# Householder reduction on one core: six small operations move from VectorE to ScalarE and GpSimd, and the orthogonal matrix is updated in each step

## The diff under test

In the step, the signed unit column SE goes to ScalarE; the masked old column ACM, the shift TT, the corrected first entry of the row, and the product of mask, first entry and tau (FM, now in two operations) go to GpSimd; VectorE takes the dot product before the scaled first entry. ScalarE copies the first entry of the row out together with the squared norm. The tree that built `qT` in `bands_stage` and its constants are taken out. In its place each step has one more matmul of v with QT, a scaled copy of the result on ScalarE, and a 128 x 128 subtraction on GpSimd.

```diff
 G (GpSimd)
-            (block_pairs: 8 memsets and 14 affine_selects for the tree)
+            G.tensor_copy(QT[:].rearrange("p (r a) -> p r a", r=4),
+                          c["ident"][:].rearrange("p (a r) -> p r a", r=4)).then_inc(basis_ready, 1)
+            for k in range(STEPS):
+                pool.wait_ge(updated, k + 1)
+                G.tensor_tensor(ACM, lap[:, first:first + 1], below[:, first:first + 1],
+                                ALU.mult).then_inc(old_column_ready, 1)
+                pool.wait_ge(norm_ready, k + 1)
+                pool.wait_ge(sign_ready, k + 1)
+                G.tensor_tensor(TT, SG, NR, ALU.mult).then_inc(shift_ready, 1)
+                pool.wait_ge(shift_ready, k + 1)
+                pool.wait_ge(rows_ready, k + 1)
+                G.tensor_tensor(vb0, vb0, TT, ALU.add).then_inc(first_entry_ready, 1)
+                pool.wait_ge(first_entry_ready, k + 1)
+                G.tensor_tensor(FIRST_MASKED, mask2, vb0, ALU.mult).then_inc(first_masked_ready, 1)
+                pool.wait_ge(first_masked_ready, k + 1)
+                pool.wait_ge(tau_ready, k + 1)
+                G.tensor_tensor(FM, FIRST_MASKED, W.taus[:, k:k + 1], ALU.mult).then_inc(factor_ready, 1)
+                pool.wait_ge(basis_ready, k + 1)
+                pool.wait_ge(basis_change_ready, k + 1)
+                G.tensor_tensor(QT[:], QT[:], change[k % 2][:], ALU.subtract).then_inc(basis_ready, 1)
 TensorE, after the two matmuls of v
+                pe.wait_ge(basis_ready, k + 1)
+                MM(q_rows[:, 0:P], v.to_broadcast([P, P]), QT[:], start=True, stop=True).then_inc(basis_product_ready, 1)
 ScalarE
                 A(SX, spread[:, k + 1:k + 2], ACT.Sign, bias=tiny[:, 0:1]).then_inc(column_signs_ready, 1)
+                act.wait_ge(column_signs_ready, k + 1)
+                A(SE, c["ident"][:, k + 1:k + 2], ACT.Copy, scale=SX).then_inc(unit_ready, 1)
                 act.wait_ge(spread_ready, k + 1)
                 A(NR, ps_x[:, 0:1], ACT.Sqrt).then_inc(norm_ready, 1)
                 A(SG, ps_x[:, 1:2], ACT.Sign, bias=tiny[:, 0:1]).then_inc(sign_ready, 1)
-                A(N2, ps_x[:, 0:1], ACT.Identity, bias=tiny[:, 1:2]).then_inc(norm2_ready, 1)
+                A(s[:, 9:11], ps_x[:, 0:2], ACT.Identity, bias=tiny[:, 1:2]).then_inc(norm2_ready, 1)
                 A(rows[k % 2][:, 0:n], ps_x[:, 1:1 + n], ACT.Copy).then_inc(rows_ready, 1)
 ...
                 A(VS, VS2, ACT.Copy, scale=2.0).then_inc(scaled_ready, 1)
+                act.wait_ge(basis_product_ready, k + 1)
+                act.wait_ge(scaled_ready, k + 1)
+                if k > 1:
+                    act.wait_ge(basis_ready, k)
+                A(change[k % 2][:], q_rows[:, 0:P], ACT.Copy, scale=VS).then_inc(basis_change_ready, 1)
 VectorE
-                dve.wait_ge(column_signs_ready, k + 1)
-                se = done(V.tensor_scalar(SE, c["ident"][:, first:first + 1], SX, None, ALU.mult))
-                own(se - 1)
-                acm = done(V.tensor_tensor(ACM, lap[:, first:first + 1], mask, ALU.mult))
-                own(se)
+                dve.wait_ge(unit_ready, k + 1)
                 dve.wait_ge(norm_ready, k + 1)
                 V.scalar_tensor_tensor(v, SE, NR, x, ALU.mult, ALU.add).then_inc(reflector_ready, 1)
                 dve.wait_ge(sign_ready, k + 1)
-                tt2 = done(V.tensor_scalar(TT2, SG, NR, 2.0, ALU.mult, ALU.mult))
-                tt = done(V.tensor_scalar(TT, SG, NR, None, ALU.mult))
+                done(V.tensor_scalar(TT2, SG, NR, 2.0, ALU.mult, ALU.mult))
                 dve.wait_ge(norm2_ready, k + 1)
-                both = done(V.scalar_tensor_tensor(SUM, NR, NR, N2, ALU.mult, ALU.add))
-                own(both)
-                dve.wait_ge(rows_ready, k + 1)
-                pr = done(V.scalar_tensor_tensor(PR, vb0, TT2, SUM, ALU.mult, ALU.add))
-                own(pr)
-                first_entry = done(V.tensor_tensor(vb0, vb0, TT, ALU.add))
+                own(done(V.scalar_tensor_tensor(SUM, NR, NR, N2, ALU.mult, ALU.add)))
+                own(done(V.scalar_tensor_tensor(PR, FIRST, TT2, SUM, ALU.mult, ALU.add)))
                 V.reciprocal(tau2, PR).then_inc(tau_ready, 1)
-                own(first_entry)
-                dve.wait_ge(tau_ready, k + 1)
-                fm = done(V.tensor_scalar(FM, mask2, tau2, vb0, ALU.mult, ALU.mult))
-                tv = done(V.tensor_scalar(TV, vb0, tau2, None, ALU.mult))
+                dve.wait_ge(first_entry_ready, k + 1)
                 dve.wait_ge(product_ready, k + 1)
                 dot = done(V.tensor_tensor_reduce(out=junk[:, 0:n], in0=av_rows[:, 0:n], in1=vb[:, 0:n], ...,
                                                   accum_out=KD2))
+                dve.wait_ge(tau_ready, k + 1)
+                tv = done(V.tensor_scalar(TV, vb[:, 0:1], tau2, None, ALU.mult))
+                own(tv)
+                hh = done(V.scalar_tensor_tensor(HH, KD2, TV, av_rows[:, 0:1], ALU.mult, ALU.subtract))
                 dve.wait_ge(column_product_ready, k + 1)
-                own(fm)
+                dve.wait_ge(old_column_ready, k + 1)
+                dve.wait_ge(factor_ready, k + 1)
                 tneg = done(V.scalar_tensor_tensor(TNEG, av, FM, ACM, ALU.mult, ALU.subtract))
-                own(dot)
-                hh = done(V.scalar_tensor_tensor(HH, KD2, TV, av_rows[:, 0:1], ALU.mult, ALU.subtract))
-                own(hh)
+                own(tneg)
                 (next column, matrix update as before; the last operation now increments `updated`)
 bands_stage
-            (the tree on TensorE, ScalarE and GpSimd that built qT; the work on the bands stays)
```

More of the change, by code:

```diff
@@ L198, in done @@
         return self.n
-LEVELS = 7
 class Reflectors:
@@ L211, in __init__, with reduction_stage @@
         self.V, self.taus = t.sb("columns", [P, P]), t.sb("taus", [P, P])
-        self.pairs = t.sb("block_pairs", [P, LEVELS, P])
-def reduction_stage(nc, c, lap, W):
+def reduction_stage(nc, c, lap, W, QT):
     with ExitStack() as ctx:
@@ L231, in reduction_stage @@
         rows = [t.sb(f"reflector_rows{n}", [P, P]) for n in range(2)]
+        change = [t.sb(f"basis_change{n}", [P, P]) for n in range(2)]
         s = t.sb("reflector_scalars", [P, 16])
-        SG, NR, SE, TT, TT2, PR, KD2, HH, N2, SUM, TV = (s[:, i:i + 1] for i in range(11))
-        columns = t.sb("reflector_columns", [P, 9])
-        ACM, FM, VTM, VS, VS2, TNEG, U, U2, SX = (columns[:, i:i + 1] for i in range(9))
+        SG, NR, TT, TT2, PR, KD2, HH, SUM, TV, N2, FIRST = (s[:, i:i + 1] for i in range(11))
+        columns = t.sb("reflector_columns", [P, 12])
+        SE, ACM, FIRST_MASKED, FM, VTM, VS, VS2, TNEG, U, U2, SX = (columns[:, i:i + 1] for i in range(11))
         ps_x = t.psum("ps_x", [P, 512])
@@ L238, in reduction_stage @@
         av = t.psum("ps_av", [P, 512])[:, 0:1]
+        q_rows = t.psum("ps_basis_rows", [P, 512])
         set_up = t.sem("constants_set")
@@ L244, in reduction_stage @@
         column_signs_ready = t.sem("column_signs_ready")
+        unit_ready = t.sem("signed_unit_column_ready")
         sign_ready = t.sem("sign_ready")
         norm_ready = t.sem("norm_ready")
+        norm2_ready = t.sem("norm_squared_ready")
         rows_ready = t.sem("rows_ready")
-        norm2_ready = t.sem("norm_squared_ready")
+        shift_ready = t.sem("first_entry_shift_ready")
+        first_entry_ready = t.sem("first_entry_ready")
+        first_masked_ready = t.sem("masked_first_entry_ready")
+        factor_ready = t.sem("masked_factor_ready")
+        old_column_ready = t.sem("old_column_ready")
         tau_ready = t.sem("half_tau_ready")
@@ L255, in reduction_stage @@
         column_product_ready = t.sem("column_product_ready")
-        pairs_ready = t.sem("block_pairs_ready")
+        updated = t.sem("matrix_updated")
+        basis_product_ready = t.sem("basis_product_ready")
+        basis_change_ready = t.sem("basis_change_ready")
+        basis_ready = t.sem("basis_ready")
         links = Links(t.sem("chain"))
@@ L272, in _ @@
             G.memset(W.taus[:], 0.0).then_inc(cleared, 1)
[L275 to L292, removed]
@@ new lines, in _ @@
+            G.tensor_copy(QT[:].rearrange("p (r a) -> p r a", r=4),
+                          c["ident"][:].rearrange("p (a r) -> p r a", r=4)).then_inc(basis_ready, 1)
+            pool.wait_ge(set_up, 4)
+            for k in range(STEPS):
+                first = k + 1
+                vb0, mask2 = rows[k % 2][:, 0:1], below2[:, first:first + 1]
+                pool.wait_ge(updated, k + 1)
[15 more added lines that the diff above has]
+                G.tensor_tensor(QT[:], QT[:], change[k % 2][:], ALU.subtract).then_inc(basis_ready, 1)
@@ L348, in _ @@
             V.tensor_tensor(spread[:, 1:2], lap[:, 0:1], below[:, 0:1], ALU.mult).then_inc(column_ready, 1)
+            dve.wait_ge(column_ready, 1)
+            V.tensor_copy(junk[:, 0:1], lap[:, 0:1]).then_inc(updated, 1)
```

(60 more changed lines are left out.)

## The program it belongs to

```python
def reference(x, adj, ...):
    h = relu(layernorm(x)); x = x + L0(h, adj)   # two graph convolutions, four small LSTMs
    h = relu(layernorm(x)); x = x + L1(h, adj)   # spectral layer, below
    h = relu(layernorm(x)); x = x + L2(h, adj)   # two linear layers with batch norm
    h = relu(layernorm(x)); return x + L3(h, adj)

def L1(features, A, W1, b1, W2, b2):
    deg = A.sum(0) + A.sum(1) - diagonal(A)
    d = where(deg > 0, rsqrt(deg), 0)
    L_norm = d[:, None] * (diag(deg) - A) * d[None, :]      # 128 x 128 here
    _, U = eigh(L_norm)
    out = relu(einsum('mn,bnd->bmd', U.T, features) @ W1 + b1) @ W2 + b2
    return einsum('nm,bmd->bnd', U, out)
```

## Where the time went without the edit

| | |
|---|---|
| time, median of 3 (lowest to highest) | 2315.14 us (2311.68 to 2315.72) |
| profiled execution, its own time / span | 2313.83 us / 2312.1 us |
| PE / DVE / ACT / POOL busy in the span | 78% / 63% / 53% / 12% |
| reduction loop, first and last start of L325 | 20.3 us and 439.3 us |
| in 300 to 440 us: DVE / PE / ACT busy of 140 us | 126.87 / 70.95 / 66.00 us |
| in 300 to 440 us: POOL busy, granted PE clock | 0.00 us, 1.00 |

### One profiled run, no edit

One profiled execution on the slowest core, in us unless ns is written; L12 is line 12 of the kernel. 1 busy time (PEld: TensorE's weight loads), 2 busy tenths in 40 slices (PEclk: granted clock), 3 DMA queues, 4 the chain that ended last, 5 costly groups with the idle time before them and its releaser, 6 DMA issues. The chain is left out here.

```text
span 2312.1 us, 27252 instructions
## 1 busy us (share of the span) xinstructions
PE 1805.4 (78%) x7726; PEld 1236.7 (53%) x7726; DVE 1455.3 (63%) x6371; ACT 1227.2 (53%) x3035; POOL 275.7 (12%) x263
## 2 busy tenths in 40 slices
PE   3555455569889989988898810988876999999999
PEld 2444444446565646564655510655533677776776
DVE  7999999647877787787878797666655122111220
ACT  3444444456566565756676501777775444444442
POOL 1000000011310221121212201221200000000000
PEclk9999999979999999999999965999987999999999
DMA  3000000010000000000000000000022000000000
GB/s 151 1 1 1 1 1 1 1 42 0 1 1 1 1 0 1 1 1 1 1 1 1 1 0 6 37 37 37 37 84 81 10 19 19 19 10 19 19 19 19
DMA packets 14198, 39.39 MB, mean 17 GB/s; under 512 B 2784, under 2 KB 5216, under 8 KB 13664
## 3 DMA queue, kind: packets, MB, share of 16 engines
q1 hardware_dynamic: 14048, 37.65, 4.5%
HBM read 20.86 MB, written 16.78 MB: 16 GB/s over the span
## 5 line engine op out<-in xcount | busy, mean ns | idle before, releaser
L1321 ACT ACTIVATE layer_gates<-layer_bank,layer_gate_bias 128x256 f32<-128x256 f32 (+2 forms) x624 | 330.6, 557 | 127.2 <-PE layer_bank L1257 116.8
L1257 PE MATMUL layer_bank<-layer_state,layer_w_hh 128*128 128x256 f32 (+2 forms) x768 | 272.4, 436 | 0.0
L1048 ACT ACTIVATE layer_normed<-network_x,layer_norm_shift,layer_norm_scale 128x128 f32<-128x128 f32 x400 | 165.5, 480 | 128.7 <-DVE layer_norm_shift L1040 128.7
L2003 PE MATMUL layer_bank<-layer_mixed,layer_w 128*128 128x512 f32 x512 | 223.5, 592 | 0.0
L1255 PE MATMUL layer_bank<-layer_nodes_by_two,layer_w_ih 128*128 128x512 f32 x416 | 194.7, 602 | 8.3 <-DVE layer_nodes_by_two L1416 4.9
L303 PE MATMUL reduction_ps_x<-reduction_spread 128*128 128x128 f32 (+62 forms) x252 | 87.2, 444 | 135.8 <-DVE reduction_spread L392 131.9
L1257 PEld LDWEIGHTS layer_bank<-layer_state,layer_w_hh 128*128 128x128 f32 x768 | 145.3, 189 | 67.2 <-issue 30.6
L1034 POOL TENSOR_TENSOR layer_norm_scale<-layer_norm_variance,constant_neg_half 128x8 f32<-128x8 f32 x52 | 92.5, 1779 | 629.7 <-DVE layer_norm_variance L1029 629.7
L1255 PE MATMUL layer_bank<-layer_nodes_by_three,layer_w_ih 128*128 128x336 f32 x352 | 134.7, 482 | 31.7 <-DVE layer_nodes_by_three L1424 26.6
L2003 PEld LDWEIGHTS layer_bank<-layer_mixed,layer_w 128*128 128x128 f32 x512 | 95.5, 190 | 111.4 <-issue 111.4
L2120 DVE COPY layer_last<-layer_bank 128x512 f32<-128x512 f32 x32 | 22.1, 690 | 210.6 <-PE layer_bank L2014 210.6
(11 more groups left out here) (375 smaller groups left out, 3822.1 us busy)
## 6 DMA issues: line engine op xcount, KB each, us to landing
x_kept<-network_x SPq DMA_DIRECT2D x16, 512.0 KB, 2.6
network_x<-x_kept SPq DMA_DIRECT2D x16, 512.0 KB, 3.5
result<-network_x SPq DMA_DIRECT2D x32, 256.0 KB, 2.0
layer_w_ih<-in_w_ihT SPq DMA_DIRECT2D x1, 1024.0 KB, 4.9
layer_w_hh<-in_w_hhT SPq DMA_DIRECT2D x1, 1024.0 KB, 7.0
layer_w<-in_l_w SPq DMA_DIRECT2D x1, 512.0 KB, 4.3
layer_w<-in_l_w SPq DMA_DIRECT2D x1, 256.0 KB, 4.1
layer_wg<-in_wg SPq DMA_DIRECT2D x2, 64.0 KB, 5.9
```

Of the source, the lines that this page charges most:

```text
L1048: ins = self.nc.scalar.activation(out[:, b, :], x[:, b, :], ACT.Relu, bias=self.shift[s][:, b:b + 1], scale=self.scale[s][:, b:b + 1])
L1257: mm = MM(out, w_hh[:, p - 1, q * P:(q + 1) * P], state[s][:, 0:columns_of(p)], start=False, stop=True)
L1321: activated[s].done(A(gate[s][:, q, 0:n], tile(s, ("gate", *step, q))[:, 0:n], ACT.Tanh if q == 2 else ACT.Sigmoid, bias=bias[:, k:k + 1]) ...
L2003: mm = MM(to[:], w2[:, k, m * P:(m + 1) * P], T2[s][:, k, :, :], start=(k == 0), stop=(k == 1))
```

## Timing with the edit

| | before | after |
|---|---|---|
| time, median of 4 (lowest to highest) | 2314.29 us (2311.68 to 2315.72) | 2284.12 us (2282.38 to 2286.65) |
| profiled execution, own time / span | 2313.83 / 2312.1 us | 2286.65 / 2284.9 us |
| first to last start of the row copy (L325 / L343), 126 steps | 419.0 us | 399.2 us |
| last row copy to first statistics of the next stage (L1018 / L960) | 34.4 us | 22.6 us |

The forecast gain was nearly twice the real one. The page of the kernel after: busy time and share of the span.

The account below looks back on a forecast made before the run. The prediction took the 126 serial Householder steps as bound mostly by VectorE's queue; 126 x 0.34 = 43 us there plus 10 us from the tree made 53 us less, so 2262 us, range 2240 to 2288 us.

Parts of the forecast that it names:

- The forecast gain: Whole kernel: 53 us less, 43 from the Householder steps and 10 from the tree, giving 2262 us.
- The tree: End of bands_stage: without the tree the stage ends some 10 us earlier, VectorE ending at 452.70 and the tree at 463.26.
- The basis update beside the chain: Householder steps: added matmul (about 0.6 us), ScalarE copy (0.28) and GpSimd subtraction (0.47) lie beside the chain.
- the strongest way to the other side: Householder steps: GpSimd work and ScalarE's copy join the chain, net 0.45 us a step lost, 2362 us; chance of slower 0.05.
- Next column to reflector 0.15 us shorter: Householder step: without SE and ACM ahead on VectorE, the reflector starts at 303.1 instead of 303.26, bound by the norm.
- VectorE's queue sets most starts: Householder steps: VectorE is busy nine tenths of the time in a serial chain of about 3.4 us each.
- Reflector to dot product: Householder step: put first, the dot product could start at about 304.07 instead of 304.79, its matmul ending at 304.19.
- The tail behind the dot product: Householder step: scaled first entry, HH and TNEG still chain, so of 0.7 us only 0.45 to 0.5 counts.
- The sum: Mean gain 0.34 us over 126 steps, 43 us, plus 10 us from the tree: 53 us, so 2262 us.

## Looking back

### Why the prediction had the direction right and the steps' gain twice too large

The main cause of the 30 us is two things that add: the tree taken out (12.8 us when it alone was left out; 11.8 us in the trace), and 126 Householder steps that are 0.159 us shorter each (3.354 to 3.195 us, 19.8 us). The steps are shorter because three operations (the shift, the corrected first entry and the masked factor) left VectorE's queue between the reflector and the next column, and would be shorter still had the dot product not been put first. With the dot product first and nothing moved a step takes 3.326 us, with the moves 3.195 us. That is shown for the moves together; the three were not separated from one another.

- **The tree: right.** Predicted was that the stage ends some 10 us earlier, as the tree ends at 463.26 us and VectorE's own work at 452.70; 11.8 us came.
- **The basis update beside the chain: right but for the late steps.** Predicted was that the added matmul, copy and subtraction cost the chain nothing, as the signs of the next step have slack until the norm. With the three left out the kernel after took 2281.71 us, 2.4 us less by the medians and 1.4 us less in the loop of the trace. Two durations were taken too short (the copy takes 0.37 us and not 0.28, the matmul 0.77 and not about 0.6), and the copy ends 0.5 us after the earlier next column started (287.62 to 288.12) and not 0.2. The slack covered this up to about step 100. In 25 late steps it ran out: ScalarE still had the copy, the sign and the unit column ahead of the root, and the reflector came 0.046 us later on average (1.238 against 1.192 us). That is the path named as the strongest way to the other side, at about 1 us in all.
- **Next column to reflector 0.15 us shorter: this step failed.** The claim was that the reflector starts late because the signed unit column and the masked old column stand ahead of it on VectorE. I read it from one step in which the reflector started 1.35 us after the next column. Its neighbours have 1.24 to 1.25 us: in the kernel before the reflector of the following step starts at 306.52, 1.24 us after 305.28.

```profile
306.52 0.22 DVE L363 SCALAR_TENSOR_TENSOR reflectors_columns<-uction_reflector_scalars,reduction_spread 128x1 f32<-128x1 f32 x1
```

  In those steps the reflector starts 0.10 us after the root ends, in both kernels; the distance is 0.10 to 0.12 us in 123 of the 126 steps of the kernel before and in 125 of the kernel after. The root hangs on the matmul. The means are 1.285 and 1.287 us. The claim that VectorE's queue sets most starts was wrong for this one, so taking the signed unit column and the masked old column off VectorE gave nothing here. It was worth only what it saved from the middle steps on, once GpSimd's subtraction held VectorE's matrix update: with both back on VectorE the loop took 4.7 us more, and the kernel 2286.35 us against 2284.12, which is inside the uncertainty of the times. The same odd step also made the period 3.37 us where its neighbours have 3.27.
- **Reflector to dot product: right in kind, too large in size.** Predicted was a start about 0.97 us after the reflector instead of 1.53; it became 1.08 (mean 1.117 instead of 1.543). I let the dot product start 0.04 us after the end of its matmul, the distance that ScalarE shows; VectorE shows 0.15 us (matmul to 289.79, dot product at 289.94).
- **The tail behind the dot product: seen, but not weighed.** Taking the dot product first puts the scaled first entry behind it, ahead of the operations that were there already. I counted about a quarter of a microsecond given back there, and 0.266 us was; what I did not ask is whether the new order is worth having. It isn't. With the operations moved and the scaled first entry left ahead of the dot product the kernel took 2270.32 us, 13.8 us less than the change, and its loop 385.9 us: 33.1 us less than before. With the dot product first and nothing moved it took 2308.90 us, ratio 0.9993. So the moves, with the two columns among them, give 33 us in the loop, the new order alone 3.5 us in the trace and nothing measurable in the time, and on top of the moves it costs 13.3 us. Once the shift, the first entry and the masked factor are off VectorE, tau is ready at about the time at which VectorE waits for the matmul (tau at 286.25, end of the matmul at 286.26 in one step of that kernel); the scaling fits into that gap and not behind it.
- **The sum.** Predicted 0.34 us a step; the kernel gave 0.159, with 0.08 to 0.14 in the first 40 steps (predicted 0.25) and 0.20 in the last 25. At the step read it was 3.27 - 3.07 = 0.20 us where 0.45 to 0.5 were counted: 0.15 to 0.16 of the difference is the reflector that came no earlier, 0.11 the dot product that came later than predicted. Both errors went the same way. The 43 us for the steps became 19.8, and 2284.12 us lies in the stated range by the width of the range, not because the sum was right.

### What to carry to other kernels

In a chain of dependent small operations, look at every operation from the last wait to the end: moving the wait's consumer forward only pays if nothing that could have run during the wait now runs behind it. Fill the wait for a matmul with whatever does not need it. And take the baseline of a loop from the mean over many iterations before reading a slack from one of them; a distance that equals "end of the producer plus a constant" is not set by the queue, however full the queue is.

### What the runs showed of the hardware

- GpSimd held VectorE up. A VectorE operation with two SBUF tensor inputs (the second matrix update, L415) took 0.46 us for 4 columns when it began with GpSimd's 128x128 subtraction (0.45 us) and ended with it, and 0.22 us for 5 columns without. Where the two overlapped in this kernel, GpSimd's subtraction was the one that began first in every step but the last, and it took 0.45 to 0.46 us in all 126; so the other direction, VectorE holding up GpSimd, is not seen here. The held update ended after the subtraction by 0.02 us at 4 columns, 0.06 us at 47 and 0.14 us at 125 (the last in the kernel with the scaled first entry ahead of the dot product), as if its columns passed only once the subtraction was done. The Trainium skill, SBUF — State Buffer, section "SBUF: two separate sides", says that a VectorE operation with two SBUF inputs and a GpSimd operation that reads SBUF take a shared port pair as an exclusive lock for the whole instruction, and that the one that starts second is blocked; the trace agrees, with 0.46 against 0.22 us. VectorE's first matrix update (L414), which reads PSUM and one SBUF tensor, took 0.34 us for 123 columns beside the subtraction, as much as without one in the kernel before (0.33 us).
- Of two consumers of a matmul in PSUM, ScalarE started 0.04 us after its end (288.55 to 288.59) and VectorE 0.15 us (289.79 to 289.94), by the trace, where ends of matmuls are modelled. Not all of the 0.15 us need be PSUM: VectorE's reflector, which reads SBUF, started 0.10 us after ScalarE's root ended (288.76 to 288.86). The Trainium skill, Perfetto Trace Analysis, section "Optimizing Scalar/DVE Operations", gives an access overhead of about 51 ns for ScalarE and about 125 ns for VectorE on PSUM; the trace agrees in the order of the two, with 0.04 and 0.15 us, but these are distances from the end of one engine to the start of another and don't test the sizes.
- GpSimd's operations on a 128x1 column took 0.19 us each and followed one another, each needing the last, every 0.27 us (in the kernel after, L292 at 285.98, L295 at 286.25, L297 at 286.52), against 0.24 to 0.25 us between dependent ones on VectorE. So small column work moved there at hardly any loss, as it kept off the chain.
